# Linear attention in stages of its own beside two edge passes, and layernorm halves added by VectorE and GpSimd

**Profiler page.** How to read it: one execution, slowest core, us unless ns; L and a number is a source line. 1 busy time by engine, 2 the same in 40 slices (tenths; PEclk the granted TensorE clock), 3 DMA queues, 4 the chain that set the end, 5 groups by cost and what they waited for, 6 DMA issues and landing times. The chain is left out here.

```text
span 7662.9 us, 89136 instructions
## 1 busy us (share of the span) xinstructions
PE 5795.8 (76%) x21954; PEld 3657.7 (48%) x21954; DVE 4051.7 (53%) x9873; ACT 2728.5 (36%) x7590; POOL 3059.9 (40%) x3137
## 2 busy tenths in 40 slices
PE   5564677777995788876976788996888848997486
PEld 3332454443552566542545553553655525564243
DVE  7876456663112899965245334215566675556401
ACT  2534366661220344410114432111555515554010
POOL 1775444533772665610007750000455505553101
PEclk9999777677997877878988888897776666987597
DMA  2534211110001555510013330001333314333122
GB/s 89 159 91 146 53 31 37 37 24 27 2 2 42 167 160 159 159 35 13 0 57 106 105 71 23 0 0 42 85 87 93 93 41 112 98 98 80 56 101 73
DMA packets 268797, 547.49 MB, mean 71 GB/s; under 512 B 86992, under 2 KB 136588, under 8 KB 263948
## 3 DMA queue, kind: packets, MB, share of 16 engines
q0 software_dynamic: 134496, 314.63, 16.4%
q1 hardware_dynamic: 133932, 228.62, 9.5%
HBM read 493.99 MB, written 49.00 MB: 71 GB/s over the span
## 5 line engine op out<-in xcount | busy, mean ns | idle before, releaser
L1463 POOL DMA_INDIRECT L3a_edges_rows<-scratch_L3a,L3a_edges_index x416 | 404.4, 972 | 905.3 <-DMA L3a_edges_last<-order_dst_last 525.7
L1463 POOL DMA_INDIRECT L_edges_rows<-scratch_L_kv,L_edges_index x416 | 506.8, 1218 | 430.7 <-PE L_edges_ps_sum L1708 197.1
L632 POOL DMA_INDIRECT L_edges_rows<-scratch_L,L_edges_index x416 | 393.3, 945 | 572.7 <-SPq L616 446.3
L1463 POOL DMA_INDIRECT L_edges_rows<-scratch_L,L_edges_index x416 | 407.9, 981 | 530.4 <-DVE L_edges_msg L1510 293.6
L1463 POOL DMA_INDIRECT L3b_edges_rows<-scratch_L3b,L3b_edges_index x416 | 399.5, 960 | 393.2 <-PE L3b_edges_ps_sum L1708 225.4
L482 POOL DMA_INDIRECT scratch_by_dst<-dst_record,dst_dest x400 | 439.6, 1099 | 271.5 <-DVE dst_dest L334 150.1
L2505 DVE TENSOR_TENSOR L_experts_gated_h<-L_experts_hidden,L_experts_ps_g 128x800 f32<-128x800 f32 x112 | 110.6, 988 | 665.7 <-PE L_experts_ps_g L2458 665.7
L1584 DVE TENSOR_TENSOR L_acc<-L_edges_ps_sum,L_acc 128x264 f32 (+1 forms) x832 | 357.0, 429 | 156.9 <-PE L_edges_ps_sum L1708 91.9
L482 POOL DMA_INDIRECT scratch_by_src<-src_record,src_dest x400 | 383.1, 958 | 124.0 <-issue 121.7
L2496 ACT ACTIVATE L_experts_hidden<-L_experts_ps_h,L_eb_sb 128x400 f32<-128x400 f32 x320 | 190.2, 594 | 647.7 <-PE L_experts_ps_h L2451 647.7
L1708 PE MATMUL L3a_edges_ps_sum<-L3a_edges_rows,L3a_edges_hot 128*128 128x264 f32 x832 | 375.8, 613 | 2.1 <-DVE L_acc L1584 2.1
(11 more groups left out here) (771 smaller groups left out, 13174.8 us busy)
## 6 DMA issues: line engine op xcount, KB each, us to landing
x<-scratch_dst_key_rows SPq DMA_DIRECT2D x50, 512.0 KB, 4.6
x<-scratch_src_key_rows SPq DMA_DIRECT2D x50, 512.0 KB, 5.0
L_experts_w<-in_L_w SPq DMA_DIRECT2D x16, 1024.0 KB
L_edges_rows<-scratch_L,L_edges_index POOLq DMA_INDIRECT x832
L_edges_lo_rows<-order_src_lo_rows SPq DMA_DIRECT2D x52, 256.0 KB
L3a_edges_lo_rows<-order_dst_lo_rows SPq DMA_DIRECT2D x52, 256.0 KB
L3b_edges_lo_rows<-order_dst_lo_rows SPq DMA_DIRECT2D x52, 256.0 KB
x<-scratch_dst_lo_rows SPq DMA_DIRECT2D x50, 256.0 KB, 3.6
```

What stands on the lines that cost most here:

```text
L632: pool.indirect_dma_start(rows[:, n % RING, k, :], None, row_table, bass.IndirectOffsetOnAxis(index[:, t:t + 1].bitcast(U32), 0)).then_inc ...
L1463: pool.indirect_dma_start(rows[:, n % RING, k, 0:RW], None, row_table, bass.IndirectOffsetOnAxis(index[:, t:t + 1].bitcast(U32), 0)).then_ ...
```

**Old kernel.**

| what | value |
|---|---|
| time, median of three | 7658.55 us |
| profiled execution: its time | 7664.92 us |
| profiled execution: its span | 7662.9 us |
| TensorE busy | 5795.8 us, 76% |
| VectorE busy | 4051.7 us, 53% |
| ScalarE busy | 2728.5 us, 36% |
| GpSimd busy | 3059.9 us, 40% |
| mean granted TensorE clock | 0.819 |
| granted clock, 1320 to 1530 us (layer 0's pass) | 0.68 |
| granted clock, 5740 to 5980 us (`L3a`'s pass) | 0.68 |

**Computes.**

```python
def layernorm(x, eps=1e-5):
    m = mean(x, -1); v = var(x, -1)
    return (x - m) / sqrt(v + eps)

def linear_attention(xn):            # 8 heads of 32 features, over all 3125 nodes
    q, k, v = elu(xn @ Wq) + 1, elu(xn @ Wk) + 1, xn @ Wv
    context = k.T @ v                # one 32 x 32 block for each head
    return ((q @ context) / (q @ sum(k))) @ Wo

# edge softmax of layer 3, each node also an edge to itself
out[n] = (sum_e w_e * value[src_e] + w_self * value[n]) / (sum_e w_e + w_self)
```

**Patch.**

- `LinearMix` is taken out. Layers 0 and 3 run the linear attention in three stages of their own: `layers` for the queries, `context` (which was there before, for layer 1) for keys, values and their product, and the new `attention_out`. In layer 0 they come behind the edge pass, in layer 3 ahead of it. Their weights are brought during `turn_rows` and `layernorm`.
- The two passes that had this guest have four PSUM banks in place of three. At four places of every batch TensorE multiplies a constant tile in bf16, 128x512, into a bank that nobody reads: 4, 3, 3 and 2 times in layer 0's pass, 1, 3, 3 and 2 times in `L3a`'s.
- In the layernorm VectorE adds the two halves of the features ahead of the mean, and GpSimd those of the squares ahead of the variance, so that TensorE has one matmul in place of two for each.
- In `finish_softmax`, for layer 3, the reciprocal of the denominator is multiplied into the two factors and no longer into the weighted rows.

```diff
-class LinearMix:
...
+IDLE = {"dual": (4, 3, 3, 2), "add": (1, 3, 3, 2)}
...
-    BANKS = 3 if guest else 4 if kind == "dot" else 5
+    filled = kind != "dot" and not guest
+    BANKS = 3 if guest else 4
+    AT_SCORE, AT_ROWS, AT_CHAIN, AT_BACK = IDLE[kind] if filled else (0, 0, 0, 0)
...
+        if filled:
+            ps_idle = s.ps("ps_idle", [P, 512])
+            idle = kit.pick[:].rearrange("p e n -> p (e n)").bitcast(BF16)
...
+                def stay_busy(count):
+                    for _ in range(count):
+                        nc.tensor.matmul(ps_idle[:], idle[:, 0:P], idle[:, 0:512], start=True, stop=True)
...
                     share(units, c)
                     if new:
                         turn_scores(n, c)
+                    stay_busy(AT_SCORE)
                     if new:
                         row_maxima(n, c)
                     add(BANKS)
+                    stay_busy(AT_ROWS)
                     if more and kind == "add":
                         expand_keys(n + 1, c + 1, r, 0)
                         expand_keys(n + 1, c + 1, r, 1)
                     if new:
                         column_maxima(n, c)
                     add(BANKS + 1, BANKS + 2)
+                    stay_busy(AT_CHAIN)
                     if new:
                         turn_back(n, c)
                         spread_factor(n, c)
                     add(*range(BANKS + 3, SB))
+                    stay_busy(AT_BACK)
...
                 def mean(c):
                     if c >= 3:
                         pe.wait_ge(centred, c - 2)
-                    for f in range(2):
-                        ins = nc.tensor.matmul(ps_mean[:, c % 3, 0:CW], kit.mean[:], chunk(src, c)[:, f], start=f == 0,
-                                               stop=f == 1)
-                    ins.then_inc(averaged, 1)
+                    pe.wait_ge(halved, c + 1)
+                    nc.tensor.matmul(ps_mean[:, c % 3, 0:CW], kit.mean[:], half[:, c % 3, :], start=True, stop=True
+                                     ).then_inc(averaged, 1)
 
                 def variance(c):
-                    pe.wait_ge(squared, c + 1)
-                    for f in range(2):
-                        ins = nc.tensor.matmul(ps_var[0:NC, 0:CW], kit.mean_to[:, c, :], square[:, c % 2, f, :],
-                                               start=c == 0 and f == 0, stop=c == NC - 1 and f == 1)
-                    ins.then_inc(spread, 1)
+                    pe.wait_ge(folded, c + 1)
+                    nc.tensor.matmul(ps_var[0:NC, 0:CW], kit.mean_to[:, c, :], fold[:, c % 2, :], start=c == 0,
+                                     stop=c == NC - 1).then_inc(spread, 1)
...
+            @block.gpsimd
+            def _(pool):
+
+                for c in range(NC):
+                    pool.wait_ge(squared, c + 1)
+                    if c >= 2:
+                        pool.wait_ge(spread, c - 1)
+                    nc.gpsimd.tensor_tensor(fold[:, c % 2, :], square[:, c % 2, 0], square[:, c % 2, 1],
+                                            ALU.add).then_inc(folded, 1)
...
+                def add_halves(c):
+                    if c >= 3:
+                        dve.wait_ge(averaged, c - 2)
+                    nc.vector.tensor_tensor(half[:, c % 3, :], chunk(src, c)[:, 0], chunk(src, c)[:, 1],
+                                            ALU.add).then_inc(halved, 1)
+
+                for c in range(3):
+                    add_halves(c)
                 for c in range(NC):
+                    if c and c + 2 < NC:
+                        add_halves(c + 2)
                     dve.wait_ge(averaged, c + 1)
+                    dve.wait_ge(halved, c + 1)
...
+                    dve.wait_ge(raised, 1)
+                    link(v.tensor_tensor(z[:], a4[:, :, :, V - 1], fall[:, 0], ALU.mult))
+                    link(v.tensor_tensor(z[:], z[:], fall[:, 1], ALU.add))
+
+                link(v.tensor_scalar(z[:], z[:] if own_dram is not None else a4[:, :, :, V - 1], 1e-30, None, ALU.max))
+                link(v.reciprocal(z[:], z[:]))
+                if own_dram is None:
+                    for h in range(H):
+                        link(v.tensor_tensor(out[:, :, h * (V - 1):(h + 1) * (V - 1)], a4[:, :, h, 0:V - 1],
+                                             bcast(z[:, :, h], V - 1, 2), ALU.mult))
+                else:
+                    for j in range(2):
+                        link(v.tensor_tensor(fall[:, j], fall[:, j], z[:], ALU.mult))
+                    for h in range(H):
+                        there = a4[:, :, h, 0:V - 1]
+                        link(v.tensor_tensor(there, there, bcast(fall[:, 0, :, h], V - 1, 2), ALU.mult))
                     dve.wait_ge(loaded, 16)
-                    dve.wait_ge(raised, 1)
                     o4 = own[:].rearrange("p t (h v) -> p t h v", h=H)
                     for h in range(H):
-                        v.tensor_tensor(a4[:, :, h], a4[:, :, h], bcast(fall[:, 0, :, h], V, 2), ALU.mult)
-                        link(v.tensor_tensor(o4[:, :, h], o4[:, :, h], bcast(fall[:, 1, :, h], V, 2), ALU.mult))
-                    link(v.tensor_tensor(sums, sums, own[:], ALU.add))
-
-                link(v.tensor_scalar(z[:], a4[:, :, :, V - 1], 1e-30, None, ALU.max))
-                link(v.reciprocal(z[:], z[:]))
-                for h in range(H):
-                    link(v.tensor_tensor(out[:, :, h * (V - 1):(h + 1) * (V - 1)], a4[:, :, h, 0:V - 1],
-                                         bcast(z[:, :, h], V - 1, 2), ALU.mult))
+                        there = o4[:, :, h, 0:V - 1]
+                        link(v.tensor_tensor(there, there, bcast(fall[:, 1, :, h], V - 1, 2), ALU.mult))
+                        link(v.tensor_tensor(out[:, :, h * (V - 1):(h + 1) * (V - 1)], a4[:, :, h, 0:V - 1], there, ALU.add))
...
+def linear_attention(kit, name, m, xn, wq, wk, wv, wo, spread, dst, floor, plus, shrink, bias=None):
+
+    q = m(f"{name}_q", [P, 2, NP])
+    ctx, den = m(f"{name}_ctx", [P, 2, D]), m(f"{name}_den", [P, 2, DEN + HEADS * NC])
+    layers(kit, f"{name}_queries", [Layer(wq, xn, q, func="elu1")])
+    context(kit, f"{name}_context", xn, wk, xn, wv, 2, ctx, True, den=den, scale=1.0 / shrink)
+    attention_out(kit, f"{name}_out", q, ctx, den, spread, wo, dst, floor, plus, shrink, bias)
...
+def attention_out(kit, name, q, ctx, den, spread, wo, dst, floor, plus, shrink, bias=None):
...
+                def through(c):
+                    for h in range(2):
+                        if c:
+                            pe.wait_ge(weighed, 2 * c - 1 + h)
+                        nc.tensor.matmul(ps_ctx[:, h, 0:CW], ctx[:, h, h * P:(h + 1) * P], chunk(q, h, c), start=True,
+                                         stop=True).then_inc(passed, 1)
+
+                def out(c):
+                    pe.wait_ge(weighed, 2 * c + 2)
+                    for o in range(2):
+                        if c:
+                            pe.wait_ge(taken, 2 * c - 1 + o)
+                        for f in range(2):
+                            ins = nc.tensor.matmul(ps_out[:, o, 0:CW], wo[:, f, o * P:(o + 1) * P], a[:, c % 2, f, :],
+                                                   start=f == 0, stop=f == 1)
+                        ins.then_inc(made, 1)
+
+                for c in range(NC):
+                    for h in range(2):
+                        ins = nc.tensor.matmul(ps_den[0:HEADS * NC, 0:CW],
+                                               den[:, h, DEN - HEADS * c:DEN - HEADS * c + HEADS * NC], chunk(q, h, c),
+                                               start=c == 0 and h == 0, stop=c == NC - 1 and h == 1)
+                ins.then_inc(summed, 1)
+                through(0)
+                pe.wait_ge(inverted, 1)
+                for c in range(NC):
+                    for h in range(2):
+                        if c:
+                            pe.wait_ge(kept, 2 * c - 1 + h)
+                        nc.tensor.matmul(ps_spread[:, h, 0:CW], spread[0:HEADS * NC, c, h, :], inv[:], start=True,
+                                         stop=True).then_inc(spreads, 1)
+                    if c:
+                        out(c - 1)
+                    if c + 1 < NC:
+                        through(c + 1)
+                out(NC - 1)
...
+                        act.wait_ge(spreads, 2 * c + h + 1)
+                        nc.scalar.copy(by_head[:, c % 2, h, :], ps_spread[:, h, 0:CW]).then_inc(kept, 1)
...
+                dve.wait_ge(summed, 1)
+                link(v.tensor_scalar(inv[:], ps_den[0:HEADS * NC, 0:CW], floor, plus, ALU.max, ALU.add))
+                v.reciprocal(inv[:], inv[:]).then_inc(inverted, 1)
+                for c in range(NC):
+                    if c >= 2:
+                        dve.wait_ge(made, 2 * c - 2)
+                    for h in range(2):
+                        dve.wait_ge(passed, 2 * c + h + 1)
+                        dve.wait_ge(kept, 2 * c + h + 1)
```

(156 more changed lines are left out.)

**Outcome.** Faster: a run takes 1.4% less time than it did.

The changed kernel takes 7549.41 us (median of four runs, 7546.27 to 7563.54) against 7659.98 us for the kernel before, run beside it: 0.9857 of the time, 95% interval 0.9843 to 0.9871, or 110 us less.

The account below looks back on a forecast made before the run. Two edge passes, mostly VectorE with engines waiting for each other every batch, were taken to set the time where the change acts; 275 + 220 + 63 + 12 − 320 = 250 us saved gives about 7,410 us, between 7,290 and 7,560.

Parts of the forecast that it names:

- 495 us from the passes: Edge passes of layers 0 and 3: at 11.3 us a batch, 52 batches save 275 us and 220 us.
- The step that failed: Edge passes: fillers fit into TensorE's waits if its clock rises from 0.68, helping bring a batch to 11.3 us.
- The rival in the prediction: Edge passes: without guest, clock halves, fillers sit between steps, batch stays 14.5 us; kernel about 7,740 us; slower: chance 0.12.
- The bank: Edge passes: a fourth bank and the fillers remove most of one late merge's 1.36 us wait for TensorE.
- The stages: Linear attention alone on the path in layers 0 and 3: 160 us each, 320 us in all.
- The layernorms: Nine layernorms: a first-half chunk falls from 2.98 to about 2.1 us, saving 7 us each, 63 us.
- The divisions: Final divisions in layer 3's `finish_softmax`: save some 12 us.

**Why the prediction was half right.**

The prediction had the direction right and the size wrong: 250 us forecast, 110 measured.

**The main cause.** Taking the linear attention out of the two edge passes made them 368 us shorter, and running it in stages of its own cost 337 us. The shorter layernorms and divisions, which alone bring the kernel before to 7589.92 us, carried 72 us of the gain, and the whole swap only 40. The forecast had counted on 495 us from the passes. They fell short because TensorE's clock was not held up in them: it was granted 0.80 on average, switching between full and half speed. Batches of layer 0's pass that stay at full speed take 11.1 us. In a stretch at half speed the filler matmuls lie in front of the small matmuls that VectorE waits for: 74 us of such waits in this pass, where the same kernel without fillers has 3. So 26 of the 51 batches took 13.7 to 14.9 us.

**The step that failed** is that the fillers fit into TensorE's waits and leave 11.3 us a batch. That sentence carried an "if its clock rises", and the sum then took it as given. The measured means were 12.75 and 12.0 us, 368 us for the two passes where 495 were counted: 127 of the missing 140 us. The size of a batch at full clock was right: with 21 fillers a batch in place of 12, the added ones put where TensorE waits for VectorE (and 13 in place of 9 in layer 3's pass), the clock of layer 0's pass was granted at 1.00, the batch took 11.2 us, and the kernel took 7424.76 us, against the 7,410 us forecast. That it came so near is in part luck: the stages cost 17 us more than forecast and the divisions gave 17 us more. Whether the number of the fillers or their places raised the clock was not separated.

**What the swap is made of.** With the guest taken out, but three banks and no fillers, the kernel took 7580.53 us against 7589.92 with the guest, a difference within the spread of the runs: the passes became 338 us shorter, and the new stages cost as much. The fourth bank then gave 90 us, and the fillers took 59 back.

**The rival in the prediction** saw the mechanism, fillers in the way at half clock, and set its price at 14.5 us a batch. Half the batches of layer 0's pass came near that, and the other half did not. It also took it that the clock falls because the guest is gone; with the fillers it rose, from 0.70 to 0.80. With the guest gone and no fillers at all the clock does fall, to 0.63, and the kernel is faster still, 7490.8 us: the low clock by itself makes a batch of layer 0's pass 12.2 us in place of 11.1, and twelve fillers in a batch with a stretch at half speed add 1.5 to 2.7 us to that. The fillers as placed cost the change 59 us.

**The bank.** The prediction counted that a fourth bank, with the fillers, removes most of the time that VectorE's merge of a sum into `acc` waits for TensorE, 1.36 us in the batch that it read. The run with three banks and no fillers took 7580.53 us, 90 us more than with four, and in layer 0's pass its merges waited 99.8 us for their sums where 43.2 were left with four. That step held: over the 104 batches of the two passes 90 us are 0.9 us a batch.

**The stages** were put at 320 us, from counted matmuls at 0.75 us and a flat sum for starts and drains, and took 337. **The layernorms** were put at 63 us. In the traces their nine stages together are 65 us shorter than with the old layernorm put back (a chunk went from 2.98 to 1.72 us, less than the 2.1 forecast), so the term was right; putting the old one back cost 49 (7598.42 us), because stages that nobody touched ran longer in the changed kernel, layer 3's second pass alone by 11 us. **The divisions** were put at 12 us, without a working, and gave 15 and 14 us in two places, as the trace has it (41.9 to 26.8 us in the first): besides a pass over the rows, the change moved VectorE's wait for a load behind work that does not need it, and 10.38 us of waiting became 0.42. That order of waits stood in the diff.

The Trainium skill, in "TensorE: Matmul & The Clock Gate" (Part 1: The HAM clock gate), says that the throttled clock is the default state and that activity lifts it. The runs agree: 0.63 with no filler, 0.81 with 12, 1.00 with 21 in each batch of the same pass.

**What to carry to other kernels.**

Filler work can cost more than the clock that it buys: in the same pass 12 fillers a batch, at a clock of 0.81, were worse than none, and 21, most of the added ones in other waits and at a clock of 1.00, better than both. Put it into waits that stay waits when the filler takes twice as long, ahead of nothing that another engine is waiting for, and judge it by the clock granted in the stretch, by the spread of the batches and by who waits behind it, not by the mean. Work that rides as a guest on a pass is not free, but neither is the stage that replaces it: before moving it out, price both. Here the pass without it saved 338 us and the stages cost 337, and what the swap gained came from the fourth bank that the pass has without a guest.

**What the runs showed of the hardware.**

- The clock takes its two levels, 1.2 and 2.4 GHz (0.5 and 1.0 as granted), in a recurring pattern in these passes: with 12 fillers layer 0's batches came as groups of 11.1 and of 13.8 to 14.9 us, over and over; without fillers nearly all lay between 11.7 and 12.4 us, at a granted clock of 0.64 or 0.50. That each level leads to the other, by where it leaves TensorE's waits, is likely but was not tried.
- Layer 3's second pass, the same code in every kernel here, took from 700.9 to 717.4 us, first scores to last, and not in the order of the kernels' times: 717.4 us in the changed kernel, 717.3 with the guest kept, 701.1 without fillers. It was longer where its granted clock was lower: 0.81 in the two longest, 0.83 and 0.84 in the two shortest. So stages that nothing touched can differ by 16 us between the profiled executions of two kernels, a seventh of the gain here; what sets the clock there was not tried.
- In the layernorm VectorE's addition of two halves took 0.57 us alone and 1.17 us when GpSimd's addition was under way (753.50 and 754.89 in the lines above). The Trainium skill, in "SBUF — State Buffer" (SBUF: two separate sides), calls the port pair that the two share an exclusive lock, taken by a VectorE instruction with two inputs in SBUF against a GpSimd one that reads SBUF; the trace agrees: in the 21 such overlaps where GpSimd had 0.18 us or more left, VectorE's addition ended 0.43 us after GpSimd's, whether it had begun 0.19 us before that end (0.62 us long) or 0.74 us before it (1.17 us). It cost little here: TensorE's matmuls of 0.84 and 0.94 us follow each other without a gap, so they set the chunk's 1.72 us.
